# Exponentials enter the PSUM accumulation as transposes instead of products with the unit matrix

### What does this kernel compute?

```python
D_MODEL, NUM_HEADS, D_HEAD, K_S = 128, 16, 8, 32        # x is (8, 512, 128): one sample of 512 tokens on each core
scores = jnp.einsum('bhqd,bhkd->bhqk', q, k) / math.sqrt(D_HEAD)
scores = jnp.where(causal, neg_inf, scores)
vals, idx = jax.lax.top_k(scores, K_S)
masked = jnp.full_like(scores, -jnp.inf)
masked = jnp.put_along_axis(masked, idx, vals, axis=-1, inplace=False)
attn = jax.nn.softmax(masked, axis=-1)
out = jnp.einsum('bhqk,bhkd->bhqd', attn, v)
...
x = x + ga * _L0_attn_ref(h, ...)
h = _layernorm(x, axis=-1) * (1 + cb) + sb
x = x + gb * _L0_ffn_ref(h, ...)
```

### What was edited?

In `exps_transposed`, the float32 product of a block of E1 with the unit matrix carries `is_transpose=True`. It writes to the same place, with the same `start` and `stop`, and the products of WORK with `minus_ident` accumulate on it as before. Of the 160 blocks of 128 keys in all, 122 took this branch; the other 38 were plain transposes already. Nothing else differs.

```diff
@@ -1026,7 +1026,8 @@
                     if whole:
                         ins = pe.transpose(pT[:, H % 2, block], E1[:, st % DEEP, k, block], ident[:, :])
                     else:
-                        pe.matmul(pT[:, H % 2, block], E1[:, st % DEEP, k, block], ident[:, :], start=c == 0, stop=False)
+                        pe.matmul(pT[:, H % 2, block], E1[:, st % DEEP, k, block], ident[:, :], start=c == 0, stop=False,
+                                  is_transpose=True)
                 if whole:
                     ins.then_inc(s["pt_full"], 1)
```

### What does the profiler show before the change?

One profiled execution on the slowest core, in us unless ns is written; L12 is line 12 of the kernel. 1 busy time (PEld: TensorE's weight loads), 2 busy tenths in 40 slices (PEclk: granted clock), 3 DMA queues, 4 the chain that ended last, 5 costly groups with the idle time before them and its releaser, 6 DMA issues. The chain is left out here.

```text
span 261.6 us, 5793 instructions; the slowest of 8 cores (256.9 to 261.6 us)
## 1 busy us (share of the span) xinstructions
PE 245.6 (94%) x1756; PEld 213.4 (82%) x1756; DVE 213.2 (82%) x867; ACT 165.4 (63%) x515; POOL 129.2 (49%) x257
## 2 busy tenths in 40 slices
PE   5998999898899899999999999999998999998896
PEld 4986888787788778888788787888996999996785
DVE  3489999999599993999999999996699998003583
ACT  2246877746867783787765978737647766552560
POOL 2522999913305493493802867724704747276000
PEclk9999999999999999999999999999999799999999
DMA  5780000000000000000000000000000000000000
GB/s 135 181 285 3 1 1 4 0 4 1 0 3 1 3 0 1 3 0 3 1 1 13 1 0 4 0 3 0 1 3 10 1 4 0 3 0 1 13 0 10
DMA packets 3636, 4.54 MB, mean 17 GB/s; under 512 B 643, under 2 KB 3213, under 8 KB 3606
## 3 DMA queue, kind: packets, MB, share of 16 engines
q1 hardware_dynamic: 3174, 3.87, 5.3%
q10 hardware_dynamic: 432, 0.31, 0.6%
HBM read 3.92 MB, written 0.26 MB: 16 GB/s over the span
## 5 line engine op out<-in xcount | busy, mean ns | idle before, releaser
L556 DVE MATCH_REPLACE8 WORK<-TOPV,WORK 128x48 f32<-128x48 f32 (+29 forms) x180 | 76.8, 434 | 0.0
L548 DVE MAX8 TOPV<-WORK 128x8 f32<-128x48 f32 (+29 forms) x180 | 71.1, 438 | 0.0
L1053 PE MATMUL pO<-VX,PT 128*128 128x128 f32 x320 | 47.8, 281 | 0.6
L475 POOL TENSOR_TENSOR fu<-fa,fc 128x128 f32<-128x128 f32 x39 | 17.8, 456 | 57.0 <-ACT fc L885 45.5
L1011 PE MATMUL pS<-KT,QB 128*128 128x128 f32 (+24 forms) x116 | 39.7, 424 | 5.5 <-ACT S L783 4.3
L1053 PEld LDWEIGHTS pO<-VX,PT 128*128 128x128 f32 x320 | 41.8, 196 | 1.7 <-ACT PT L818 1.6
L818 ACT ACTIVATE PT<-pT 128x128 f32<-128x128 f32 (+3 forms) x64 | 27.8, 435 | 20.9 <-PE pT L1041 20.4
L1029 PE MATMUL pT<-w_ident,E 128*128 128x128 f32 x244 | 38.5, 289 | 0.0
L1029 PEld LDWEIGHTS pT<-w_ident,E 128*128 128x128 f32 x244 | 31.0, 192 | 6.9 <-issue 5.2
L1041 PE MATMUL pT<-minus_ident,WORK 128*128 128x128 f32 x244 | 35.6, 277 | 0.0
L1041 PEld LDWEIGHTS pT<-minus_ident,WORK 128*128 128x128 f32 x244 | 31.2, 192 | 0.2
(11 more groups left out here) (172 smaller groups left out, 456.9 us busy)
## 6 DMA issues: line engine op xcount, KB each, us to landing
w_w<-in_w SPq DMA_DIRECT2D x3, 832.0 KB
w_wmod_cols<-in_wmod_cols ACTq DMA_DIRECT2D x2, 128.0 KB, 4.7
xres<-in_x SPq DMA_DIRECT2D x4, 64.0 KB, 2.7
out<-osum SPq DMA_DIRECT2D x4, 64.0 KB, 1.6
xin<-in_x SPq DMA_DIRECT2D x1, 192.0 KB, 4.5
w_wmod_rows<-in_wmod_rows SPq DMA_DIRECT2D x1, 128.0 KB
xin<-in_x SPq DMA_DIRECT2D x1, 64.0 KB, 2.5
w_ident<-in_ident SPq DMA_DIRECT2D x1, 64.0 KB, 4.5
```

Source lines behind the costliest of these rows:

```text
L548: dve.max(TOPV[:, slot, k, 8 * r:8 * r + 8], src[:, slot, k, 0:n]).then_inc(s["search"], 1)
L556: dve.match_replace(out=WORK[:, slot, k, 0:n], in_to_replace=TOPV[:, slot, k, 8 * r:8 * r + 8], in_values=src[:, slot, k, 0:n], imm_value= ...
L1053: ins = pe.matmul(pO[:, VW * k:VW * k + VW], PT[:, H % 2, P * c:P * c + P], VX[:, c, k % NG, :], start=c == 0, stop=c == blocks - 1)
```

### How long did it take before?

| | us |
|---|---|
| time, median of 3 runs | 262.22 (261.82 to 263.36) |
| profiled execution, its own time | 263.4 |
| its span, slowest core | 261.6 (cores 256.9 to 261.6) |
| PE busy / weight loads | 245.6 / 213.4 |
| DVE busy | 213.2 |
| ACT busy | 165.4 |
| POOL busy | 129.2 |

### What was predicted before the run?

The prediction took TensorE and VectorE to bound the kernel in turn. Of 13.6 us less TensorE work, 10 us reaching the end, minus 2.5 for new waits, plus 1 behind the search, gave 8.5 us less: 253.7 us, range 249 to 259.5.

### Did it help?

Change in run time: -3.7%.

The changed kernel takes 252.56 us (median of 4 runs, 251.54 to 253.5), against 262.12 us for the kernel before beside it: a ratio of 0.963, 95% interval 0.957 to 0.968, or 9.6 us less. The profiled execution took 251.54 us, with cores of 247.2 to 249.8 us.

The account below looks back on a forecast made before the run.

Parts of the forecast that it names:

- both engines bound the kernel in turn: From about 80 us to the search's end near 222 us, TensorE never free, VectorE full in some stretches, with holes in others.
- The price of a block: TensorE's 122 changed blocks: 0.11 us less each, 13.6 us less work in all.
- Where it counts: Savings before the hole at 185 us let VectorE move up nearly 12 us; later ones vanish until the search ends.
- VectorE's last long stop: VectorE's last long hole, at 185 us; about 90 blocks, some 10 us of savings, have passed by then.
- The rival: Experiments' theory 1b: TensorE's queue bounds throughout; 6.8 us gained from steps 1 to 12, 2.8 to 4.0 from 13 to 15.
- The deduction for new waits: TensorE's new waits for ScalarE and GpSimd, whose work does not shrink: 2 to 3 us taken off, 2.5 in the sum.
- Behind the search: Tiles that follow the search: about 1 us of TensorE's further savings reaches the end.
- The prediction's rival: TensorE, with holes, gets a lower clock in several stretches; losing over 13.6 us gives about 265 us; chance of slower 0.09.

### Why was the prediction right?

It said that both engines bound the kernel in turn, and that results which come late in TensorE's order of work make VectorE wait; that 13.6 us of TensorE's work go and about 8.5 us of them reach the end; and gave 253.7 us. The kernel takes 252.56 us.

**The cause, outright.** VectorE's search is a row of operations that the change does not shorten (VectorE is busy for 213 to 214 us in both kernels). Between its operations stand a few small ones of the second norm and the router, whose inputs come behind TensorE's products in the order of the pieces, directly, through ScalarE or through GpSimd. Before, VectorE waited 13.1 us at these, in three long stops of 5.1, 4.0 and 2.6 us and some short ones; after, 3.0 us. The search became 9.4 us shorter (207.65 to 198.25 us), and the kernel 9.6 us faster. With the saved passes put back in their own place the stops are back (11.2 us), and the kernel took 260.2 us. With as many passes put behind the products with the values instead, so that each tile is transposed as early as in the changed kernel, it took 258.94 us with stops of 9.0 us; so the gain is the length of TensorE's queue, and at most the 1.2 us between the two in the search are the shorter way of a single tile. And with 16 us more taken off TensorE, by leaving out most products of WORK, the search became only 0.6 us shorter: what bounds it now is VectorE.

**The price of a block: right, and a term was missing.** The prediction took 0.11 us a block, 13.6 us in all, from rows where full-size float32 work stood ahead of the group (122 x 0.11 is 13.4; the unrounded 0.45 us for four blocks gives 13.7). That step is what the changed kernel shows. But on about 41 of the 49 tiles the group follows a short product, nearly always the 16-column bf16 product of the mask, and there the first float32 product costs 0.08 us more than in a row and the first transpose 0.03 us (4 blocks 0.97 against 0.89 us, and 0.47 against 0.44 us). That is 2.1 us more, so some 15.6 us of TensorE's work went (the busy time of these instructions fell by 15.9 us, 38.5 to 22.6 us). With the passes put back in their own place and only this saved the search took 205.6 us, 2.1 us less than before, for the very same number of TensorE instructions (1756). The Trainium skill, in the page "TensorE: Matmul & The Clock Gate", section "Terms", calls the transpose mode four times faster for FP32. Here it is twice: 0.11 against 0.22 us a block in a row, 122 instructions against 244; the measurement decides.

**Where it counts: right for the search.** The prediction had the savings ahead of VectorE's last long stop reach the end, and those between it and the end of the search vanish. Transposes in steps 1 to 12 alone, 86 of the 122 blocks, gave a search of 197.8 us, the whole gain, and a time of 252.52 us; in steps 13 to 15 alone, 36 blocks, they gave a search of 208.0 us, no gain, and 263.54 us, ratio 1.002 (0.999 to 1.005). The rival, that TensorE is bound throughout and each block is worth the same, asked for 255.3 us and for 258.1 to 259.3 us.

**The deduction for new waits: too large.** The prediction took 2.5 us off the 10 us that it let VectorE move up by, for new waits of TensorE for ScalarE and GpSimd. VectorE's stops fell from 13.1 to 3.0 us, so 10.1 us went, and the search gained 9.4 us: 0.7 us were lost, not 2.5. The two errors, the missing 2.1 us of work and the large deduction, both made the forecast too slow, by 1.1 us together; the clock, below, took some of this back.

**Behind the search: about 1 us, as forecast, where the clock holds.** The prediction gave the tiles that follow the search 1 us. From the start of the search's last operation to the end of the span it was 39.7 us before and 38.8 us after, medians of the cores. On cores with a mean granted clock of 0.998 or more it is 39.0 us before and 37.7 us after (one core only), and 38.7 us with the passes put back in their place, at a granted clock of 1.00 to the end. All executions agree: with the late transposes alone the cores that kept a clock of 0.983 or more took 258.0 us in the mean against 258.95 us before. That this 1 us does not show in the time of that kernel is the clock's doing, and the next paragraph's matter.

**The clock: the other side came, but small.** The prediction's rival was a clock that falls once TensorE has holes, at a cost of more than 13.6 us and a time of 265 us. No such cost came, but the clock did fall, and the forecast's sum has nothing for it. Over its four executions 7 of the changed kernel's 32 cores had a mean granted clock of 0.973 to 0.978 and took 250.3 us in the mean, against 248.1 us for the other 25, and each time the slowest core is one of the 7. With the transposes in steps 13 to 15 alone it was 23 of 80 cores (0.970 to 0.979), with 260.9 us against 258.0 us. In the kernel before (192 cores beside the experiments), with the early transposes alone (32) and with the passes put back at either place (32 and 64) no core was below 0.985. So the falls come with the time that is freed in steps 13 to 15, not with the transposes there, as both kernels with the passes put back have these too.

In the profiled execution of the changed kernel two of eight cores had 0.74 from 180 to 200 us. Their search took 198.6 and 198.7 us, 0.4 us more than the others': VectorE was the bound there, so most of the slow products' time fell into TensorE's slack; their spans, 249.8 and 249.7 us, are still the longest of the eight. Timeline of such a core (core 5), expert products ahead of the fall to the lower level (1.2 GHz) and in it:

```profile
185.72 0.28 PE L1093 MATMUL M<-w_ident,rw 128*9 128x128 f32 x1 [0.88 <-DVEq L647]
186.36 0.49 PE L1105 MATMUL F<-h2T,w_w 128*128 128x128 f32 x2 [0.35 <-ACT rwT L877]
186.68 0.39 PE L1106 MATMUL F<-h2T,w_w 128*128 128x128 f32 x2
187.00 0.48 PE L1107 MATMUL F<-rwT,w_sel 9*128 9x128 f32 x2
187.41 0.80 PE L1105 MATMUL F<-h2T,w_w 128*128 128x128 f32 x2
```

The first slot's three products take 1.05 us (186.36 to 187.41); the first of the second slot's takes 0.80 us for two instructions that took 0.49 us. Just ahead TensorE had stood idle for 0.88 and 0.35 us, waiting for VectorE's routing and ScalarE's copy, of which the first is a wait that the kernel before did not have here. Core 7 shows the same waits and no fall, so they are what came before it, not shown to be its cause. Another rule would have made the clock fall by the transposes themselves: the Trainium skill, page "TensorE: Matmul & The Clock Gate", section "Part 4: PE-mode transpose", says that transposes do not count as busy for the clock in the way that products do. No run here bears that out: with the saved passes put back in their place as further transposes, 282 against the changed kernel's 160 and the 38 before, and TensorE as full as before (94% of the span), the granted clock was 0.996 to 0.998 on every core of the profiled execution (0.992 to 0.999 before), and 0.985 to 0.999 over all executions (0.985 to 1.0 before).

### What carries over to other kernels?

Where two engines are both nearly full, look for the stops of the one whose work cannot shrink, and follow each back to the queue that was late: time saved on the late queue ahead of a stop shortens it, and time saved between the last stop and the end of that engine's row turns into idle time of the late engine. Here 86 of the 122 blocks gave all of the search's gain, and the last 36 none of it; these saved 1 us in the work behind the search, and lower granted clocks on some cores, which set the time, took it back. So the sum of saved work is only an upper bound, and the granted clock of the slowest core is worth a look in every execution. An operation that is only 0.5 us long on a third engine can hold the chain for 5 us if it stands in program order behind work fed by the late queue.

### What did the runs show of the hardware?

- A float32 transpose of a 128x128 block takes one instruction and 0.11 us of TensorE's queue in a row, the product with the unit matrix two and 0.22 us. The instructions' own durations hardly differ: 285 ns is the mean of the transposes, 289 ns that of the products.
- Behind a bf16 product of 16 columns the first float32 product takes 0.08 us more than in a row, the first transpose 0.03 us; behind a float32 product of 8 columns it is as much (4 blocks 0.97 and 0.47 us).
- With 16 us less work on TensorE than the changed kernel (most products of WORK left out), the mean granted clock was 0.948 to 0.956 on all cores of the profiled execution, and the kernel still became 3.1 us faster.
- With 13.4 us of work put back on TensorE as transposes, no core had a mean granted clock below 0.985 (96 cores); without it 7 of 32 had 0.973 to 0.978.
